# A state-space and expert layer on one core: the opening's loads, first decays and small steps rewritten

## The chip, the cores and the metric

One core of a Trainium2 chip runs the whole program. Its engines are TensorE (PE), VectorE (DVE), ScalarE (ACT), GpSimd (POOL) and SyncE (SP, which here only issues transfers). Each engine runs its own list of instructions in the order written and stops at a wait until a semaphore has been raised; transfers run on 16 DMA engines. The metric is the device time in microseconds of one execution.

## The reference

The input `x` is 8 sequences of 512 tokens with 128 features. The first layer is a selective state-space block, the second a mixture of 16 experts with a capacity. What matters here is the first:

```
x   = layernorm(x);  xn = x * rsqrt(mean(x*x) + 1e-6) * norm_w
x_branch, gate = split(xn @ W_in.T)                       # 256 channels each
xc  = silu(conv1d_4taps(x_branch) + conv_b)
dt  = soft_clamp(softplus(xc @ W_dt.T + b_dt), 0.001, 0.1, 0.5)
Bp  = xc @ W_B.T;  Cp = xc @ W_C.T                        # 16 states
dA  = exp(soft_clamp(dt * -exp(soft_clamp(A_log)), -8, 8, 0.5))   # a tanh inside
for t in range(512):                                      # the scan
    h = h * dA[t] + dt[t] * Bp[t] * xc[t]
    if t % 10 == 0:  h = h * min(20 / norm(h), 1)         # norm over 256 x 16 states
    y[t] = h @ Cp[t] + D_param * xc[t]
out = layernorm(x) + scale * (y * silu(gate)) @ W_out.T   # then x + out, layernorm, experts
```

## The kernel before

Time is cut into windows of 60 tokens (9 windows), and a window into six segments of 10 tokens, since the norm of the state restarts the scan after each tenth step; there are 52 segments, the last one short. A tile of `x` holds 64 tokens (`GRID`, three of them a margin for the convolution) of all 8 sequences: two halves of 64 partitions times four columns of 128 features.

For each window the kernel normalises `x` (statistics on DVE, `ln_in`; powers on POOL, `ln_pool`; the scaled tiles `xx`, the residual, and `xnb`), transposes `xnb` on PE (`turn_x`) into `xnT`, multiplies by four tap matrices per half of the channels (`project_x`, eight matmuls of 488 columns, each recorded as two), makes `xc` (`silu_x` on ACT, `make_xc` on DVE), projects the step size (`project_dt`), B and C (`project_bc`) and the gate (`project_gate`), and makes `dt` on ACT: `exp_dt`, `log_dt`, `clamp_dt` (a tanh) and `scale_dt`. ACT needs a table load for the logarithm and one to come back to tanh.

From `dt` ACT makes the decays in two steps. `steps_tanh(v, half, k0, k1)` runs 32 activations (two halves of the channels times 16 states) for three segments at a time, and `decay` takes an exponential of one of four granules of the 256 rows (0-82, 82-128, 128-210, 210-256) for one segment. Per segment POOL makes the inputs of the scan (`products`, four multiplications), DVE runs four scans (`scan`, one per granule), multiplies by C (`c_mult`) and restarts the state; the norm of the last state goes ACT (`square_last`), PE (`norm_sum`), DVE (`take_norm`), POOL (`root`), DVE (`factor`), PE (`norm_spread`), DVE (`restart`). PE sums the outputs of the segment before (`sum_y`). B and C of a window go out to DRAM and come back spread over all partitions (`store_bc`, `spread_b`, `spread_cp`, `load_cd`, all on SP).

The order of the work is written out by hand in each engine's list. The six segments of a window also carry the preparation of the next two windows in fixed places, window 1 in segments 0 to 5. What lies ahead of segment 0 is the opening. There SP issues all loads on one queue: `W_in`, `conv_w`, `x` as two transfers of 61 rows (L633), `W_dt` (L637), nine small ones up to `Wg` (L646), `W_C`, `W_B`, then a copy of all of `x` into a padded DRAM tensor `xpad` (L651), from which windows 2 to 8 are loaded later. ACT and DVE wait for eleven of these loads at once:

```
act.wait_ge(ld_w, 16 * N_WLOAD)          # L927
dve.wait_ge(ld_w, 16 * N_WLOAD)          # L1366
```

The first decay waits for all 32 tanhs of the first half (`tanh_done`, L947). The tap matrices are made on DVE (L1369, eight multiplications), transposed on PE (L1480, 18 transposes) and copied out of PSUM by DVE and ACT.

Of the kernel before, what the change touches and what calls it, by code (L numbers as in the profile page):

```python
# [5 lines left out]
ALU = mybir.AluOpType  # L6
# [30 lines left out]
def mamba_moe(nc, x, norm_w, W_in, conv_w, conv_b, W_dt, b_dt, W_B, W_C, A_log, D_param, W_out,  # L37
# [28 lines left out]
    with ExitStack() as ctx:  # L66
# [9 lines left out]
        xpad = dram("xpad", (TOK + GRID, DM))  # L76
# [32 lines left out]
        pad = sb("pad", [P, 1])  # L109
        tri = sb("tri", [P, P])  # L110
# [74 lines left out]
        ld_w = sem("ld_w"); ld_bc = sem("ld_bc"); ld_x = sem("ld_x"); ld_xx = sem("ld_xx")  # L185
# [3 lines left out]
        st_pad = sem("st_pad"); st_b = sem("st_b"); st_c = sem("st_c"); st_b0 = sem("st_b0"); st_xx = sem("st_xx")  # L189
# [3 lines left out]
        taps_ready = sem("taps_ready"); wtr_done = sem("wtr_done"); w_ready = sem("w_ready")  # L193
# [24 lines left out]
        N_WLOAD = 11  # L218
# [406 lines left out]
        def _(sp):  # L625

            sp.dma_start(win_n, W_in.rearrange("(k p) c -> p k c", p=P)).then_inc(ld_w, 16)
            sp.dma_start(conv_c[:], conv_w.rearrange("(k p) o t -> p k (o t)", p=P)).then_inc(ld_w, 16)
            xq = x.rearrange("(i q) t m -> q t i m", q=2)

            def load_x_direct(t0, n, j0):
                for q in range(2):
                    sp.dma_start(xt[q * GRID + j0:q * GRID + j0 + n, :, :], xq[q, t0:t0 + n]).then_inc(ld_x, 16)  # L633

            sp.wait_ge(const_dve, 1)
            load_x_direct(0, GRID - 3, 3)
            sp.dma_start(z[:, 10 * P:14 * P].rearrange("p (j c) -> p j c", j=H),  # L637
                         W_dt.rearrange("(j p) c -> p j c", p=P)).then_inc(ld_w, 16)
            sp.dma_start(z[:, 16 * P:18 * P], W_out).then_inc(ld_w, 16)
            sp.dma_start(cbh[:], conv_b.rearrange("(k p) -> p k", p=P), allow_slow_non_contiguous=True).then_inc(ld_w, 16)  # L640
            sp.dma_start(bdt[:], b_dt.rearrange("(k p) -> p k", p=P), allow_slow_non_contiguous=True).then_inc(ld_w, 16)
            sp.dma_start(dpar[:], D_param.rearrange("(k p) -> p k", p=P), allow_slow_non_contiguous=True).then_inc(ld_w, 16)
            sp.dma_start(asc[:], A_log.rearrange("(k p) n -> p k n", p=P)).then_inc(ld_w, 16)
            sp.dma_start(nw[:], norm_w.rearrange("(p o) -> p o", o=1)).then_inc(ld_w, 16)
            sp.dma_start(rs[:], residual_scale.unsqueeze(0).to_broadcast([P, 1])).then_inc(ld_w, 16)
            sp.dma_start(wg_s[:], Wg).then_inc(ld_w, 16)  # L646
            sp.wait_ge(const_dve, 5)
# [88 lines left out]
            sp.wait_ge(xn_ready, 1)  # L736
            load_x_direct(WIN - 3, GRID, 0)
# [11 lines left out]
            sp.wait_ge(st_pad, 32)  # L749
            load_x(2)  # L750
# [28 lines left out]
        def _(pool):  # L779
# [9 lines left out]
            def ln_pool(v, part):  # L789
# [6 lines left out]
                def step(ins):  # L796
                    n[0] += 1
                    ins.then_inc(ln_small, 1)
                    pool.wait_ge(ln_small, LNK * v + n[0])
# [12 lines left out]

            def make_u(v, hf):
                pool.wait_ge(dt_step, 2 * (v + 1))
# [56 lines left out]
            pool.wait_ge(const_dve, 6)  # L871
            for part in range(3):
                ln_pool(0, part)
# [11 lines left out]
            pool.wait_ge(u_done, 2)  # L885
            pool.wait_ge(ld_b0, 16)
            for hf in range(H):
                pool.tensor_tensor(sqb[:, hf * RH:(hf + 1) * RH].rearrange("p (n b) -> p n b", b=B),
                                   cols(u[:, 0], hf)[:, :, 0].unsqueeze(1).to_broadcast([P, NST, B]),
                                   b0b[:], ALU.mult).then_inc(pre_done, 1)  # L890
# [34 lines left out]
        def _(act):  # L925

            act.wait_ge(ld_w, 16 * N_WLOAD)  # L927
# [14 lines left out]
            def decay(G):  # L942
# [3 lines left out]
                if g == 0:  # L946
                    act.wait_ge(tanh_done, 2 * w + (1 if s < HALF else 2))  # L947
# [17 lines left out]
            def norm_x(v):  # L965

                act.wait_ge(ln_small, LNK * (v + 1))
# [23 lines left out]
            def tanh_gate(v, hf):  # L991
                act.wait_ge(g_done, 2 * v + hf + 1)
                if hf == 0:
                    at_least(act, yg_done, SPW * (v - 1))
                act.activation(sgn[:, v % 2, hf, :], bankc((PA, PB)[hf]), ACT.Tanh).then_inc(tg_done, 1)
# [7 lines left out]
            def evac_bc(v):  # L1003
# [11 lines left out]
                if v == 0:  # L1015
                    act.copy(b0s[32:32 + NST, :], grp(ps[32:32 + NST, PB, 0:B * COLS])[:, :, 0]).then_inc(b0_ready, 1)
# [33 lines left out]
            def steps_tanh(v, half, k0, k1):  # L1050
# [11 lines left out]
                if k1 == H * NST:  # L1062
                    ins.then_inc(tanh_done, 1)

            act.wait_ge(wtr_done, 5)
            act.copy(wT[:, 12:16, :].rearrange("p k c -> p (k c)"), ps[:, 3, :])
            act.copy(wT[:, 16:18, :].rearrange("p k c -> p (k c)"), ps[:, 4, 0:2 * P]).then_inc(w_ready, 1)
            evac_xT(0)
# [16 lines left out]
            steps_tanh(0, 1, 0, 9)  # L1085

            for S in range(NSEG):
# [3 lines left out]

                decay(NG * S + 2)
                decay(NG * S + 3)

                if s == 0:
                    if prep:
                        if w == 0:
                            silu_x(v1, 0)
# [25 lines left out]
                if s == 0:  # L1124
# [14 lines left out]

                if s == 2:  # L1140
# [12 lines left out]
                if s == 0:  # L1153
                    steps_tanh(w, 1, 10, 22)
                elif s == 1:
# [3 lines left out]
                    steps_tanh(w, 1, 27, 28)  # L1159
                elif s == 2:  # L1160
# [581 lines left out]
```

## Time and profile before

| | us |
|---|---|
| median of 3 runs (781.96 to 785.38) | 783.05 |
| the profiled execution | 785.19 |
| its span, first to last instruction | 783.4 |

| engine | busy us, share of the span |
|---|---|
| PE | 639.7, 82% |
| DVE | 593.8, 76% |
| ACT | 580.7, 74% |
| POOL | 603.0, 77% |

The span is read in three stretches. The opening runs from 0 to the first scan at 64.4 us, the 52 segments from there to about 633 us, and routing and experts after that. In the segments all four engines are busy more than 90% of the time, so no single one can be named from shares alone; in the opening each waits most of the time. Times below are microseconds from the start of the span.

### The profile page before, as it was taken

How to read it: one execution, taken by the hardware profiler on the slowest of the kernel's cores; microseconds unless marked ns; L12 is line 12 of the kernel's file. 1: busy time of each engine (PE TensorE's matmuls, PEld its weight loads, DVE VectorE, ACT ScalarE, POOL GpSimd, SP SyncE). 2: the span in 40 equal slices, each digit the busy share in tenths (PEclk: the TensorE clock that was granted, in tenths of full speed). 3: DMA queues.
4: the chain of work that ended last, by engine and by line, in shares of the span. 5: the costliest groups of instructions: out<-in, count | busy, mean ns of one | idle time of the engine just before them, and what ended most of it. 6: DMA issues, size and time to landing. Idle time of an engine off the chain costs nothing.

```text
span 783.4 us, 12716 instructions
## 1 busy us (share of the span) xinstructions
PE 639.7 (82%) x3892; PEld 472.2 (60%) x3892; DVE 593.8 (76%) x968; ACT 580.7 (74%) x1215; POOL 603.0 (77%) x600
## 2 busy tenths in 40 slices
PE   0846898989998998999999899899979771586674
PEld 0422666667666665666667666676757761576564
DVE  3435989999999989999999999999987955612211
ACT  0289898999999999999999999999887621322220
POOL 1235989998999999999899999999887830566663
PEclk9977989999999999999999999999977895599997
DMA  3341143134323514432441261343333013144451
GB/s 90 120 147 57 53 161 97 59 111 134 111 57 99 165 49 123 137 100 73 130 146 49 87 190 49 96 129 108 96 86 106 15 41 88 51 136 143 149 170 38
DMA packets 59490, 79.28 MB, mean 101 GB/s; under 512 B 13508, under 2 KB 46350, under 8 KB 59394
## 3 DMA queue, kind: packets, MB, share of 16 engines
q1 hardware_dynamic: 56866, 72.44, 30.9%
q0 software_dynamic: 2560, 6.08, 2.5%
q8 instruction: 29, 0.48, 0.3%
q14 instruction: 35, 0.29, 0.1%
HBM read 66.91 MB, written 13.90 MB: 103 GB/s over the span
## 4 chain that ended last, share of the span: by engine, by line
PE 30%; DVE 18%; POOL 17%; issue 14%; ACT 11%; SPq 3%; another core or an unknown queue 3%; DMA 3%; POOLq 0%; DVEq 0%; ACTq 0%
DVE h L1288 10%; PE ps L1607 9%; POOL h L833 7%; ACT z L1059 5%; PE ps L1503 3%; PE ps L1597 3%; POOL h L847 3%; PE ps L1582 3%; PE ps L577 3%; POOL nrm L858 2%; PE ps L590 2%; ACT ps L951 2%; DMA z<-in_L_ffn_w_dram 2%; DVE bst L1207 2%
## 5 line engine op out<-in xcount | busy, mean ns | idle before, releaser
L1288 DVE TENSOR_TENSOR_SCAN h<-ps,h 128x902 f32<-128x902 f32 x204 | 317.9, 1607 | 20.3 <-ACT ps L951 13.1
L833 POOL TENSOR_TENSOR h<-u,scr 128x640 f32<-128x640 f32 x208 | 298.5, 1468 | 1.7
L1059 ACT ACTIVATE z<-dtb,asc 128x240 f32<-128x240 f32 x576 | 237.5, 486 | 0.3
L1607 PEld LDWEIGHTS ps<-h,ident 128*128 128x128 f32 x1428 | 208.9, 199 | 24.7 <-issue 13.8
L1607 PE MATMUL ps<-h,ident 128*128 128x160 f32 x1428 | 214.8, 310 | 3.5 <-DVE h L1339 3.2
L951 ACT ACTIVATE ps<-z 128x820 f32<-128x820 f32 (+1 forms) x208 | 139.2, 691 | 30.6 <-DVE h L1288 22.7
L1339 DVE TENSOR_TENSOR h<-h,ps 128x800 f32<-128x800 f32 (+4 forms) x161 | 116.4, 725 | 4.9 <-PE ps L1597 4.5
L1597 PE MATMUL ps<-cdg,ones_w 128*128 128x480 f32 x208 | 100.1, 573 | 0.0
L847 POOL TENSOR_TENSOR h<-h,scr 128x800 f32<-128x800 f32 (+1 forms) x52 | 89.7, 1725 | 0.9 <-DVE h L1304 0.7
L1503 PE MATMUL ps<-xnT,wT 128*128 128x488 f32 x144 | 74.2, 631 | 0.8 <-ACT xnT L940 0.8
L858 POOL TENSOR_TENSOR nrm<-s,half_e 8x1 f32<-8x1 f32 x52 | 33.6, 646 | 46.9 <-DVE s L1251 46.8
L961 ACT ACTIVATE sqb<-h 128x208 f32<-128x208 f32 x102 | 44.6, 437 | 18.3 <-DVE h L1288 13.0
L362 POOL DMA_INDIRECT out_dram<-z,sidx x32 | 32.0, 1001 | 28.9 <-DVE z L511 21.2
L1582 PEld LDWEIGHTS ps<-sqb,sel 128*8 128x8 f32 x832 | 27.0, 91 | 44.4 <-ACT sqb L961 39.4
L1588 PEld LDWEIGHTS ps<-ident,fac 8*128 8x128 f32 x104 | 16.2, 193 | 59.0 <-DVE fac L1256 56.1
L1582 PE MATMUL ps<-sqb,sel 128*8 128x32 f32 x832 | 33.7, 195 | 18.1 <-ACT sqb L961 15.5
L854 POOL TENSOR_TENSOR h<-h 128x320 f32<-128x320 f32 x51 | 45.0, 882 | 4.0
L502 DVE TENSOR_SCALAR h<-ps 128x512 f32<-128x512 f32 x16 | 11.0, 689 | 46.8 <-PE ps L577 22.2
L354 POOL DMA_INDIRECT z<-rows_d,gidx x32 | 33.2, 1039 | 15.6 <-issue 9.2
L577 PE MATMUL ps<-z 128*128 128x256 f32 x128 | 35.8, 425 | 10.0 <-DMA z<-in_L_ffn_w_dram 8.6
L1503 PEld LDWEIGHTS ps<-xnT,wT 128*128 128x128 f32 x144 | 27.7, 206 | 23.7 <-issue 18.2
L1523 PE MATMUL ps<-xc,wT 128*128 128x488 f32 x72 | 35.9, 604 | 6.0 <-DVE xc L1235 6.0
(177 smaller groups left out, 840.1 us busy)
## 6 DMA issues: line engine op xcount, KB each, us to landing
scr<-b_d SPq DMA_DIRECT2D x52, 640.0 KB, 4.4
scr<-c_d SPq DMA_DIRECT2D x52, 200.0 KB, 4.3
z<-in_L_ffn_w_dram SPq DMA_DIRECT2D x32, 256.0 KB
xx_d<-xx SPq DMA_DIRECT2D x8, 256.0 KB, 2.2
xxr<-xx_d SPq DMA_DIRECT2D x8, 256.0 KB, 2.7
cdg<-cdg_d SPq DMA_DIRECT2D x52, 37.8 KB
rows_d<-h2b SPq DMA_DIRECT2D x16, 120.0 KB, 2.0
rows_d<-xxr SPq DMA_DIRECT2D x16, 120.0 KB, 2.2
```

Of the source, the lines that this page charges most:

```text
L577: ins = pe.matmul(ps[:, 2 + 2 * q + c // 2, (c % 2) * CAP:(c % 2 + 1) * CAP], w1s[:, k, c * P:(c + 1) * P], xTs[:, q, :], start=True, stop ...
L833: pool.tensor_tensor(o.rearrange("p (n b) t -> p n b t", b=B), us.unsqueeze(1).to_broadcast([P, nn, B, SEG]), bb[:, S % RING, n0 * BS:(n0 ...
L847: pool.tensor_tensor(m, m, cc4[:, S % RING, :].rearrange("p (r t) -> p r t", t=SEG)[:, :, 0:n] .unsqueeze(1).to_broadcast([P, H, NP * B, n ...
L858: pool.tensor_tensor(nrm8[:], s8[:], half_e[:], ALU.pow).then_inc(pow_done, 1)
L951: act.activation(region(G)[:, 0:(r1 - r0) * SLOT].rearrange("p (r c) -> p r c", c=SLOT)[:, :, 1:1 + n], zall[:, r0:r1, SEG * s:SEG * s + n ...
L1059: ins = act.activation(zrow[:, k, :, t0:t1], dtb[:, v % 2, hf, :].rearrange("p (b c) -> p b c", b=B)[:, :, 1 + t0:1 + t1], ACT.Tanh, scale ...
L1288: dve.tensor_tensor_scan(hs, region(G)[:, 0:(r1 - r0) * SLOT], hs, 0.0, ALU.mult, ALU.add).then_inc(gscan, 1)
L1339: dve.tensor_tensor(m, m, ps[:, bk, c0:c0 + (n1 - n0) * BS].rearrange("p (r t) -> p r t", t=SEG)[:, :, 0:n] .unsqueeze(1).to_broadcast([P, ...
L1503: ins = pe.matmul(bankc((PA, PB)[hf]), wT[:, hf * TAPS + k, :], xnT[:, :, k:k + COLS], start=(k == 0), stop=(k == TAPS - 1))
L1582: ins = pe.matmul(ps[0:B, YB, NCOL:NCOL + H * NST], sel[:, b, :], sqb[:, b * H * NST:(b + 1) * H * NST], start=(b == 0), stop=(b == B - 1))
L1597: pe.matmul(ps[:, CBANK[j], 0:(n1 - n0) * BS], ones_w[:], cdg[:, S % 2, n0 * BS:n1 * BS], start=True, stop=True).then_inc(cb_done, 1)
L1607: pe.matmul(ps[:, YB, 0:H * BS], ident[:], hr[:, :, n * B:(n + 1) * B, 0:SEG], start=(n == 0), stop=False)
```

## The change

Loads. SP issues `x` first, each half as a transfer of 48 rows and one of 13; the others follow in a new order. `W_in`, `conv_w`, `norm_w` and `conv_b` are issued from ACT's own queue. The eleven-load semaphore is split (`ld_tap`, `ld_small` for six loads, `ld_wd`, `ld_bc`, `ld_wo`). The tile of window 1 is loaded into `xxr`, the residual's tile, which is not in use before segment 6. `xpad` and the copy into it are gone: windows 2 to 8 are loaded from `x`; the last takes 35 rows where it took 64.

Weights. ACT makes four tap matrices and DVE four, without the factor 0.5, which moves with `norm_w` into a vector `nwh`. PE transposes in four groups with semaphores of their own and the last two after `turn_x(0)`; ACT and DVE copy the groups out as they come.

Small steps. POOL's first normalisation computes what `xnb` needs ahead of what `xx` needs. B and C of window 0 go to a PSUM bank of their own, and DVE, not ACT, copies them out, copies the gate of window 0 out of PSUM into `u` (`keep_gate`), copies `xnT` of window 1, and scales `dt`; the first state is computed on DVE from a column `u0`. The gate's two tanhs of window 0 move from ahead of the first decays to the end of segment 0, and its products to segment 1.

Decays. The tanhs of the first half window stand in four pieces, each ahead of the decay that needs it; the nine tanhs of the second half that stood ahead of segment 0, and more, move into the ends of segments 0 and 1 and into segment 2. Window 1's `silu_x` stands after each of the two squares of segment 0, and all four matmuls of its `project_dt` stand after `norm_spread(1)`.

```diff
-            sp.dma_start(win_n, W_in.rearrange("(k p) c -> p k c", p=P)).then_inc(ld_w, 16)
-            load_x_direct(0, GRID - 3, 3)
+            for q in range(2):
+                for t0, t1 in ((0, 48), (48, GRID - 3)):
+                    sp.dma_start(xt[q * GRID + 3 + t0:q * GRID + 3 + t1, :, :], xq[q, t0:t1]).then_inc(ld_x0, 16)
...
-            sp.dma_start(xpad[0:TOK, :].rearrange("(r k) m -> r (k m)", r=P), ...
+            for q in range(2):
+                sp.dma_start(xxr[q * GRID:(q + 1) * GRID, :, :], xq[q, WIN - 3:WIN - 3 + GRID]).then_inc(ld_x1, 16)
...
             def load_x(v):
+                n = min(GRID, T - t0)
+                    sp.dma_start(xt[q * GRID:q * GRID + n, :, :], xq[q, t0:t0 + n]).then_inc(ld_x, 16)
...
         @block.scalar
-            act.wait_ge(ld_w, 16 * N_WLOAD)
+            act.dma_start(win_n, W_in.rearrange("(k p) c -> p k c", p=P)).then_inc(ld_tap, 16)
+            act.dma_start(conv_c[:], conv_w.rearrange("(k p) o t -> p k (o t)", p=P)).then_inc(ld_tap, 16)
...
+            act.wait_ge(ld_tap, 32)
+            for k in range(TAPS):
+                ins = act.activation(nat[:, k, :], win_n[:, 0, :], ACT.Identity, scale=conv_c[:, 0, k:k + 1])
...
-            evac_bc(0)
             log_dt(0)
             clamp_dt(0)
-            scale_dt(0)
-            tanh_gate(0, 0)
-            tanh_gate(0, 1)
-            steps_tanh(0, 0, 0, 16)
-            evac_xT(1)
-            steps_tanh(0, 0, 16, 32)
+            act.wait_ge(dt_step, 2)
             act.wait_ge(da_zero, 1)
+            steps_tanh(0, 0, 0, 11)
             decay(0)
+            steps_tanh(0, 0, 11, 16)
             decay(1)
-            steps_tanh(0, 1, 0, 9)
...
+                if S == 0:
+                    steps_tanh(0, 0, 16, 27)
                 decay(NG * S + 2)
+                if S == 0:
+                    steps_tanh(0, 0, 27, 32)
                 decay(NG * S + 3)
...
+                if S == 0:
+                    tanh_gate(0, 0)
+                    tanh_gate(0, 1)
+                    steps_tanh(w, 1, 0, 12)
...
         @block.vector
             cap_e(0)
-            norm_x(1)
+            evac_bc()
+            keep_gate(0)
+            keep_gate(1)
+            dve.wait_ge(xT_done, 2)
+            dve.tensor_copy(xnT[:].rearrange("p b t -> p (b t)"), bank(PA)).then_inc(xnT_ready, 1)
+            scale_dt()
...
         @block.tensor
                 norm_spread(S + 1)
+                if S == 0:
+                    project_dt(v1, 0, 0)
+                    project_dt(v1, 1, 0)
                 if s == 0 and prep:
                     project_dt(v1, 0, 1)
                     project_dt(v1, 1, 1)
```

SP at the start of the program; `xt` is the tile of `x`, `win_n` and the other weights lie in `z`. Before:

```order
L627 DMA z<-in_L_attn_W_in_dram 128x4x128
L628 DMA conv_c<-in_L_attn_conv_w_dram 128x2x4
L633 DMA xt<-in_L_attn_x_dram 61x4x128 [waits const_dve]
L633 DMA xt<-in_L_attn_x_dram 61x4x128
L637 DMA z<-in_L_attn_W_dt_dram 128x2x256
L639 DMA z<-in_L_attn_W_out_dram 128x256
```

and now:

```order
L636 DMA xt<-in_L_attn_x_dram 48x4x128
L636 DMA xt<-in_L_attn_x_dram 13x4x128
L636 DMA xt<-in_L_attn_x_dram 48x4x128
L636 DMA xt<-in_L_attn_x_dram 13x4x128
L637 DMA asc<-in_L_attn_A_log_dram 128x2x16
L638 DMA rs<-n_L_attn_residual_scale_dram 128x1
```

The loads of `x` moved ahead of all others and no longer wait for DVE's clearing of the tile; `W_in` and `conv_c` left this queue.

ACT from `dt` to the end of segment 0's first square; `z<-dtb,asc` are the tanhs, `ps<-z` the decays, `sgn` the gate, `sqb` the square. Before:

```order
L1029 ACTIVATE dtb<-dtb 128x976 [waits dt_step]
L995 ACTIVATE sgn<-ps 128x488 [waits g_done,dt_step]
L995 ACTIVATE sgn<-ps 128x488 [waits g_done]
L1059 ACTIVATE z<-dtb,asc 128x8x30 x16
L940 COPY xnT<-ps 128x512 [waits g_done,xT_done]
L1059 ACTIVATE z<-dtb,asc 128x8x30 x16
L951 ACTIVATE ps<-z 128x82x10 [waits tanh_done,da_zero]
L951 ACTIVATE ps<-z 128x46x10
L1059 ACTIVATE z<-dtb,asc 128x8x30 x9
L951 ACTIVATE ps<-z 128x82x10 [waits gscan]
L951 ACTIVATE ps<-z 128x46x10 [waits gscan]
```

and now:

```order
L1041 ACTIVATE dtb<-dtb,spb 128x976 [waits ln_step]
L1076 ACTIVATE z<-dtb,asc 128x8x30 [waits da_zero,dt_step]
L1076 ACTIVATE z<-dtb,asc 128x8x30 x10
L966 ACTIVATE ps<-z 128x82x10 [waits tanh_first]
L1076 ACTIVATE z<-dtb,asc 128x8x30 x5
L966 ACTIVATE ps<-z 128x46x10 [waits tanh_first]
L1076 ACTIVATE z<-dtb,asc 128x8x30 x11
L966 ACTIVATE ps<-z 128x82x10 [waits gscan,tanh_first]
L1076 ACTIVATE z<-dtb,asc 128x8x30 x5
L966 ACTIVATE ps<-z 128x46x10 [waits gscan,tanh_done]
L976 ACTIVATE sqb<-h 128x26x8 [waits nrm_done,gscan]
```

The four decays of segment 0 now stand behind 11, 16, 27 and 32 tanhs, where they stood behind 32, 32, 41 and 41.

PE in segment 0 and the start of segment 1; `ps<-xc,wT` is `project_dt` of window 1, `ps<-h,ident` is `sum_y`, `ps<-sqb,sel` is `norm_sum`. Before:

```order
L1597 MATMUL ps<-cdg,ones_w 128x480 [waits ld_cd0,rs_s]
L1523 MATMUL ps<-xc,wT 128x488 [waits x_read,xc_ready]
L1582 MATMUL ps<-sqb,sel 8x32 [waits sq_done]
L1582 MATMUL ps<-sqb,sel 8x32 x7
L1597 MATMUL ps<-cdg,ones_w 128x400
L1523 MATMUL ps<-xc,wT 128x488 [waits x_read,xc_ready]
L1588 MATMUL ps<-ident,fac 128x8 [waits rec_done]
L1523 MATMUL ps<-xc,wT 128x488 [waits x_read,xc_ready] x2
L1607 MATMUL ps<-h,ident 128x160 [waits h0_ready,cm_done]
```

and now:

```order
L1697 MATMUL ps<-sqb,sel 8x32 [waits sq_done]
L1697 MATMUL ps<-sqb,sel 8x32 x7
L1712 MATMUL ps<-cdg,ones_w 128x400
L1703 MATMUL ps<-ident,fac 128x8 [waits rec_done]
L1635 MATMUL ps<-xc,wT 128x488 [waits x_read,xc_ready] x4
L1722 MATMUL ps<-h,ident 128x160 [waits h0_ready,cm_done]
```

Two of the four matmuls of `project_dt` moved from ahead of `norm_spread` to behind it, in front of `sum_y`.

## Rows read from the trace of the kernel before

**Rows 1.** Chain of waits, opening: start us, us, engine and line

```profile
6.96 5.96 SPq L637
...
16.46 2.44 DMA wg_s<-in_L_ffn_Wg_dram
...
20.88 4.09 PE ps L1480 x18
...
26.58 8.55 PE ps L1503 x16
...
49.57 1.04 ACT sgn L995 x2
```

**Rows 2.** Timeline, opening: start, us, engine line op out<-in xcount [idle before <-releaser]

```profile
1.85 5.06 SPq L633 DMA_DIRECT2D xt<-in_L_attn_x_dram  x2
...
16.54 0.87 DVE L1207 BATCH_NORM_STATS2 bst<-xt 128x6 f32<-128x128 f32 x4 [10.41 <-DMA xt<-in_L_attn_x_dram]
...
18.27 1.05 POOL L804 TENSOR_TENSOR lnp<-lnp,neghalf_e 128x4 f32<-128x4 f32 x1
...
18.92 1.67 DVE L1369 TENSOR_SCALAR z<-z,conv_c 128x128 f32<-128x128 f32 x8 [1.09 <-DMA wg_s<-in_L_ffn_Wg_dram]
...
22.54 1.10 DVE L1228 TENSOR_SCALAR xnb<-xt,lnp 128x128 f32<-128x128 f32 x4
...
24.75 1.06 PE L1491 MATMUL ps<-ident,xnb 128*128 128x128 f32 x4
...
25.85 0.59 ACT L940 COPY xnT<-ps 128x512 f32<-128x512 f32 x1
```

**Rows 3.** Windows: length, busy PE PEld DVE ACT POOL (x), clock, DMA share, GB/s

```profile
3.50:13.50 10.00, 0.00 (x0) 0.00 (x0) 2.32 (x3) 0.00 (x0) 0.00 (x0) 1.00 0.07 20
```

**Rows 4.** DMA issues from 0 to 70: count, KB each, median us to landing

```profile
scr<-b_d SPq DMA_DIRECT2D x4, 640.0 KB, 5.1
...
conv_c<-in_L_attn_conv_w_dram SPq DMA_DIRECT2D x1, 4.0 KB, 2.6
```

**Rows 5.** Timeline of PE: matmuls of 488 columns in segment 0

```profile
71.51 1.99 PE L1523 MATMUL ps<-xc,wT 128*128 128x488 f32 x2 [4.85 <-DVE xc L1235]
...
78.83 1.90 PE L1523 MATMUL ps<-xc,wT 128*128 128x488 f32 x4
```

**Rows 6.** Timeline of ACT and DVE, step size and first tanhs

```profile
39.89 0.67 ACT L1000 ACTIVATE dtb<-ps,bdt 128x488 f32<-128x488 f32 x1 [0.97 <-PE ps L1523]
40.59 0.67 DVE L1241 TENSOR_SCALAR dtb<-dtb 128x976 f32<-128x976 f32 x1 [3.51 <-ACT dtb L1000]
...
43.76 1.28 ACT L1020 ACT_TABLE_LOAD   x1
...
48.52 1.02 ACT L1029 ACTIVATE dtb<-dtb 128x976 f32<-128x976 f32 x1
...
50.50 6.29 ACT L1059 ACTIVATE z<-dtb,asc 128x240 f32<-128x240 f32 x16
```

**Rows 7.** Timeline of SP and POOL: B spread, products of segment 0

```profile
48.41 0.82 SPq L685 DMA_DIRECT2D scr<-b_d  x2
...
56.42 5.69 POOL L833 TENSOR_TENSOR h<-u,scr 128x640 f32<-128x640 f32 x4
```

**Rows 8.** Windows, tanhs to segment 3, and segment 1

```profile
49.50:104.70 55.20, 41.02 (x188) 24.02 (x189) 36.89 (x54) 51.20 (x109) 42.48 (x42) 0.78 0.34 104
...
79.80:90.30 10.50, 10.47 (x64) 6.98 (x62) 9.87 (x12) 8.67 (x17) 9.71 (x9) 1.00 0.21 55
```

**Rows 9.** ACT's waits, 49.5 to 104.8: us in total, times, longest

```profile
ACT sqb L961 <- DVE h L1288: 1.8, 2, 1.6
```

**Rows 10.** Timeline: first scans of segments 0 and 3, decay of 3

```profile
64.44 3.14 DVE L1288 TENSOR_TENSOR_SCAN h<-ps,h 128x902 f32<-128x902 f32 x2 [6.50 <-ACT ps L951]
...
104.72 1.31 ACT L951 ACTIVATE ps<-z 128x820 f32<-128x820 f32 x2
...
105.59 2.04 DVE L1288 TENSOR_TENSOR_SCAN h<-ps,h 128x902 f32<-128x902 f32 x1 [0.63 <-ACT ps L951]
```

More of the change, by code:

```diff
@@ L869, in out_pool @@
                 pool.tensor_tensor(nbias2[:], nmean2[:], rstd2[:], ALU.mult).then_inc(rstd2_done, 1)
[L871 to L873 removed]
+            pool.wait_ge(const_dve, 1)
+            ln_pool_first()
             pool.memset(tri[:], 1.0).then_inc(const_pool, 1)
@@ L1221, in norm_x, with add_norm @@
+                at_least(dve, xT_done, v)
+                for i in range(TILES):
+                    ins = dve.tensor_scalar(xnb[:, i, :], src[:, i, :], lnp[:, 1, i:i + 1], lnp[:, 3, i:i + 1],
+                                            ALU.mult, ALU.add)
+                ins.then_inc(xn_ready, 1)
+            def add_norm(v):
+                src = (xt, xxr)[v]
+                if v == 0:
+                    dve.wait_ge(ln_first, 8)
                 at_least(dve, st_xx, 16 * v)
                 for i in range(TILES):
-                    ins = dve.tensor_scalar(xx[:, i, :], xt[:, i, :], lnp[:, 4, i:i + 1], lnp[:, 2, i:i + 1],
+                    ins = dve.tensor_scalar(xx[:, i, :], src[:, i, :], lnp[:, 4, i:i + 1], lnp[:, 2, i:i + 1],
@@ L1232, in make_xc, with keep_gate, scale_dt @@
+            def keep_gate(hf):
+                dve.wait_ge(g_done, hf + 1)
+                dve.tensor_copy(u[:, 1, hf, :], bankc((PA, PB)[hf])).then_inc(gr_ready, 1)
+            def scale_dt():
+                dve.wait_ge(dt_step, 1)
+                dve.tensor_scalar(dtb[:, 0], dtb[:, 0], 0.0495 / 0.5, 0.0505, ALU.mult, ALU.add).then_inc(dt_step, 1)
             def make_xc(v, hf):
@@ L1424, in _ @@
                 scan(S, 1)
-                if s == 0 and w == 0:
-                    make_xc(v1, 0)
+                if S == 0:
+                    ln_in(2)
+                if S == 1:
+                    make_gate(0, 0)
+                    make_gate(0, 1)
                 scan(S, 2)
@@ L1623, in sum_y @@
                 ins.then_inc(y_done, 1)
+            turn_weights()
             turn_x(0)
-            pe.wait_ge(w_ready, 2)
-            pe.wait_ge(const_dve, 7)
-            pe.wait_ge(asc_s, 4)
-            for hf in range(H):
-                project_x(0, hf)
-            for hf in range(H):
-                project_dt(0, hf, 0)
-                project_dt(0, hf, 1)
+            pe.wait_ge(ld_wo, 32)
+            for k in range(16, 18):
+                ins = turn_w(k, nat[:, k, :])
+            ins.then_inc(wtr_done, 1)
+            pe.wait_ge(w_x0, 1)
+            project_x(0, 0)
+            pe.wait_ge(w_x1, 1)
+            project_x(0, 1)
+            pe.wait_ge(w_rest, 1)
+            project_dt(0, 0, 0)
             project_bc(0, 0)
+            project_dt(0, 1, 0)
+            project_dt(0, 0, 1)
+            project_dt(0, 1, 1)
             project_bc(0, 1)
@@ L1638, in _ @@
             turn_x(1)
+            project_x(1, 0, 0, 2)
             norm_sum(0)
+            project_x(1, 0, 2, 3)
             norm_spread(0)
-            for hf in range(H):
-                project_x(1, hf)
+            project_x(1, 0, 3, 4)
+            project_x(1, 1)
+            pe.wait_ge(const_dve, 6)
+            pe.wait_ge(w_out, 1)
+            for done in (cs_ready, bsb_ready, b0_ready):
+                pe.wait_ge(done, 1)
             pe.wait_ge(rs_s, 4)
```

285 lines of the change are left out of this document (177 added, 108 removed).

## The prediction, made before the changed kernel was run

> **What bounds the kernel now.** I read the page's busy shares first. They name no engine in the 52 segments, where all are above 90%, but the opening is thin: the first scan starts at 64.4 us [rows 10], 8% of the span. So I followed the chain of waits through the opening [rows 1]. Its first 19 us are transfers alone: SP's queue stands still for 6 us while it issues `W_dt`, then walks through the small loads until `Wg` lands at 18.9. What fills the queue is `x`: the two 61-row loads are issued from 1.85 [rows 2], and in the ten microseconds after 3.5 the DMA engines are busy to 0.07, one sixteenth, and move 20 GB/s [rows 3]. DVE gets `x` at 16.54. Then the chain goes through 18 transposes on PE, `project_x`, the step size, the gate, and 32 tanhs; the first scan idles 6.5 us for its decay [rows 1, 6, 10]. From there to segment 3 ACT is the tight engine: 51.2 of 55.2 us busy, and segment 3's third scan still waits 0.63 for the decay that starts at 104.72 [rows 8, 10]. That decay is my milestone. From it on ACT, DVE, PE and POOL carry the same lists as before, and routing and experts are untouched, so what is gained at 104.72 is gained at the end.
>
> **Loads and weights.** A free issue costs SP 0.41 [rows 7], so the fourth piece of `x` goes out at about 2.0. A small load lands 2.6 after its issue [rows 4]. If all 16 engines take the pieces, `x` is there at 4.6. If 13 rows go through one engine like 61, the two pieces' 53 KB take 2.7 us at 20 GB/s [rows 3], the first is issued at 1.2, and `x` is there at 6.5 at the latest. I take 5.9, near the narrow end, as 61 rows are the nearest case.
>
> The Trainium skill has a rule for it (DMA: Bandwidth & Descriptors, Why a DMA increments its semaphore by 16 and not by 1): a transfer runs on the largest number of engines up to 16 that divides its outermost size. The trace agrees for 61, which has no divisor but 1 [rows 3]; by the rule 48 rows get 16 engines and 13 get 13, `x` lands at 4.6, and my sum would be 1.3 better. The same page (Issuing engines are not separate DMA queues) speaks against the second queue: it saves only issue time. By that, ACT's four loads are worth some 1.6 us of SP's queue, and no bandwidth.
>
> After `x`: statistics on DVE 1.3 (16.54 to the end of the aggregation at 17.83), to 7.2. POOL's add and power ended 1.5 after that, at 19.32 [rows 2]; the reordered list has two short operations more ahead of `xnb`, together 2.0, to 9.2, and `xnb` takes 1.10 on DVE, to 10.3. Beside it the weights: `W_in` and `conv_w` are issued by 1.3 and at hand by 4 [rows 4], ACT makes its four tap matrices, DVE its four at 0.21 each after the statistics, to 8.1; PE turns 12 more at 4.09/18 = 0.23 each, to 10.8 [rows 1, 2]. So PE's transposes, not `x`, come last by half a microsecond. `turn_x` 1.06, the copy of `xnT` 0.59, and `project_x` starts at 12.6 where it started at 26.58: **14.0 us** gained. The copies of the weights on ACT and DVE lie beside this.
>
> `project_x` took 8.55 [rows 1]. PE's matmuls of that width run at two rates, two records in 1.99 and four in 1.90 [rows 5]; at these its 16 would take 15.9 or 7.6. As before, PE has been transposing for some microseconds ahead of it, so I keep 8.55, near the fast rate: it ends at 21.15.
>
> **Step size.** In before, 5.43 us pass from there to the second `exp_dt`, which ends at 40.56 [rows 1, 6]. Two of the six matmul records that stood between now run earlier; that saves 0.9, to 25.7: 14.9 gained. Then ACT waited for B and C and copied them, until the table load at 43.76 [rows 6]: 3.2 us, now on DVE and PE beside ACT. The table load follows at once and covers DVE's 0.67 of `cap_e`. That makes 18.1. `scale_dt` goes from 1.02 on ACT to DVE, where the row of the same shape says 0.67 [rows 6]: **18.4**, `dt` at 31.1 for 49.54. Its cover: DVE has until then the three copies, two gate copies and `xnT` of window 1, which end about half a microsecond before. If PE is at its low clock then, the gate comes later and `scale_dt` slips by up to 2.
>
> **Decays and deferred work.** Moving the gate's tanhs and splitting the first 32 brings the first decay forward: 11 tanhs at 6.29/16 = 0.39 [rows 6] and one decay, at 36.3. The scan's other input is later: the spread of B was issued 4.7 after ACT's last copy of it (43.74 to 48.41), lands 5.1 later, and two products take 2.8 [rows 4, 7]; with B copied by 27.0 this gives 39.6. So the first scan starts about 25 us earlier. That is no gain yet, since the third decay comes after 27 tanhs and two decays, near 43, and what ACT put off still has to be done.
>
> So I count ACT's work up to the milestone. In before, 51.2 us were busy between 49.5 and 104.7, 4.0 idle [rows 8]. The list after `dt` is the same set of instructions in another order, less the copy of `xnT` (0.59 [rows 2]), which DVE makes: 50.6. From 31.1, with no idle, segment 3's decay starts at 81.7; with the old 4.0 at 85.7. Of the old idle, 1.8 was waiting for a scan ahead of a square [rows 9], which deferred tanhs now fill. New idle stands behind PE: the eight records of `project_dt` for window 1 all come after `norm_spread(1)`, 3.8 to 8.0 us [rows 5], with 12 tanhs (4.7) as cover; and `sum_y` and `norm_sum` queue behind them. I take 1.9: the decay at 83.6, **21.1** earlier than 104.72. Bounds 19.0 to 23.0.
>
> **What else moves.** The copy of `x` into DRAM goes; nothing waited for its bytes, so its price is nil and its absence a small relief to window 1's load. The last window's 35 rows may run on few engines: 140 KB at 20 GB/s is 7 us, once, for a tile that is wanted a segment later, so nothing, and at the worst 3 if SP's next loads queue behind it.
>
> **Rivals.** (a) The 48-row pieces run narrow as well: all 250 KB at 20 GB/s take 12.5, `x` comes at 15, 9 later than summed, and 12 remains: 773. For it speaks only that one engine did carry 61 rows. (b) The deferred work is not hidden: ACT keeps its old 4.0 of idle and PE, thinner in the opening, costs 2 more ahead of `dt`: 17, or 768. (c) Everything goes well: `x` at 4.6 and no idle on ACT: 24.3, or 761. (d) Slower: PE's clock stays low through the segments. In segment 1 PE is busy 10.47 of 10.50 us with the clock at its high level [rows 8]; at the low level, half of it, such a segment takes some 9 us more. From the third such segment the gain is gone; five would give about 809. Against it: the clock's mean was 0.78 up to segment 3 and 1.00 in segment 1 [rows 8], so it came back as soon as PE was loaded.
>
> **How the numbers follow.** The profiled execution took 785.19; 21.1 off gives 764.1. That execution lies 2.1 above the median of the runs, 783.05, so the times of the rivals, like 764.1, go down by 2.1 for a median: forecast 762, (a) 771, (b) 766, (c) 759, (d) 807. Chances: 759.5 to 765.5 around the forecast 58%; (b) and worse short of (a), 765.5 to 769, 17%; (c) and better 18%; (a) 5%; (d) 2%. The range 757 to 769 leaves out (a), (d) and the far end of (c). A measurement tells about 0.5% (4 us) from no change: faster 0.97, same 0.01, slower 0.02.
>
> **What would show it.** Statistics of `x` on DVE near 6; `project_x` near 12.6; the first tanh near 31, with no table load or copy of B between it and `exp_dt` but the two needed; the first scan near 40; segment 3's third scan near 84.5, behind its decay. If `x` comes near 15, (a) holds; if the tanhs begin on time and that decay comes after 86, (b). The prediction is wrong if a wait that I set beside ACT becomes the last: DVE's list ahead of `scale_dt`, B's way through DRAM, or PE's order in segment 1.

## The result and the profile after

| | us |
|---|---|
| median before (10 runs, 780.13 to 785.75) | 781.79 |
| median after (10 runs, 755.56 to 764.90) | 762.57 |
| ratio after to before, 95% interval | 0.974 (0.971 to 0.977) |
| profiled execution after, its span | 765.61, 763.9 |

The changed kernel is faster by 2.6%. The profiled execution went from 785.19 to 765.61: 19.6 less, where 21.1 had been summed. The median went down by 19.2. The timeline of the changed kernel through the opening (start, duration, engine, line, operation, out<-in, count, idle time before it and what ended it) answers [rows 1, 2, 6]:

```profile
5.88 0.87 DVE L1244 BATCH_NORM_STATS2 bst<-xt 128x6 f32<-128x128 f32 x4 [1.11 <-DMA xt<-in_L_attn_x_dram]
7.98 2.82 PE L1567 MATMUL ps<-ident,z 128*128 128x128 f32 x12 [0.27 <-DVE z L1440]
9.22 1.12 DVE L1266 TENSOR_SCALAR xnb<-xt,lnp 128x128 f32<-128x128 f32 x4 [1.23 <-POOL lnp L812]
10.59 1.06 PE L1600 MATMUL ps<-ident,xnb 128*128 128x128 f32 x4
12.42 7.17 PE L1615 MATMUL ps<-xnT,wT 128*128 128x488 f32 x16 [0.34 <-ACT xnT L951]
23.72 0.67 ACT L1019 ACTIVATE dtb<-ps,bdt 128x488 f32<-128x488 f32 x1 [0.15 <-PE ps L1635]
24.41 1.28 ACT L1037 ACT_TABLE_LOAD   x1
29.17 0.67 DVE L1301 TENSOR_SCALAR dtb<-dtb 128x976 f32<-128x976 f32 x1 [0.56 <-ACT dtb L1041]
29.87 4.36 ACT L1076 ACTIVATE z<-dtb,asc 128x240 f32<-128x240 f32 x11 [0.74 <-DVE dtb L1301]
34.27 0.86 ACT L966 ACTIVATE ps<-z 128x820 f32<-128x820 f32 x1
38.18 3.14 DVE L1360 TENSOR_TENSOR_SCAN h<-ps,h 128x902 f32<-128x902 f32 x2 [0.90 <-POOL h L842]
```

DVE has `x` at 5.88, and from there each step follows the last within about a microsecond. The table load stands directly behind the second `exp_dt`, as B and C no longer lie between. The first scan starts at 38.18 and waits for POOL's products, no longer for its decay.

The same view from segment 0 to segment 3, and the last group of four scans of the program:

```profile
48.78 0.65 DVE L1306 SCALAR_TENSOR_TENSOR xc<-thx,xc 128x488 f32<-128x488 f32 x1
51.26 0.88 POOL L863 TENSOR_TENSOR h<-h 128x320 f32<-128x320 f32 x1
51.38 1.28 DVE L1306 SCALAR_TENSOR_TENSOR xc<-thx,xc 128x488 f32<-128x488 f32 x1
55.31 1.46 POOL L842 TENSOR_TENSOR h<-u,scr 128x640 f32<-128x640 f32 x1
55.63 1.66 DVE L1317 SCALAR_TENSOR_TENSOR sgn<-sgn,u 128x488 f32<-128x488 f32 x1
56.33 1.21 ACT L1019 ACTIVATE dtb<-ps,bdt 128x488 f32<-128x488 f32 x2
56.73 1.88 POOL L842 TENSOR_TENSOR h<-u,scr 128x640 f32<-128x640 f32 x1
57.22 1.92 DVE L1317 SCALAR_TENSOR_TENSOR sgn<-sgn,u 128x488 f32<-128x488 f32 x1
59.06 3.12 DVE L1360 TENSOR_TENSOR_SCAN h<-ps,h 128x902 f32<-128x902 f32 x2
61.12 0.57 ACT L976 ACTIVATE sqb<-h 128x208 f32<-128x208 f32 x1 [3.58 <-DVE h L1360]
84.33 1.42 ACT L966 ACTIVATE ps<-z 128x820 f32<-128x820 f32 x2
599.92 6.17 DVE L1360 TENSOR_TENSOR_SCAN h<-ps,h 128x902 f32<-128x902 f32 x4
```

Segment 3's decay starts at 84.33, 20.39 earlier than in [rows 10]. The last four scans started at 620.31 before and at 599.92 now, again 20.39 earlier: what is gained at the milestone does arrive. That the two agree to the hundredth is chance, as the stretch between them took 513.3 to 517.6 in the runs below. What follows them, mostly routing and experts, took 163.1 of the span before and 164.0 in this execution, and that 0.9 is why the span is shorter by 19.5 only.

One row in this list is out of line. The gate's two products (L1317) take 1.66 and 1.92, and ACT's longest idle time, 3.58 ahead of the square at 61.12, ends with the scan that stood behind them. ACT's waits from 29 to 85 (us in total, times, longest), for [rows 9]:

```profile
ACT sqb L976 <- DVE h L1360: 3.6, 1, 3.6
ACT z L1076 <- DVE dtb L1301: 0.7, 1, 0.7
```

And the stretch from just ahead of the first tanh to segment 3's decay as one window (length, busy time of PE, PEld, DVE, ACT and POOL, clock, DMA share, GB/s), which answers the first of [rows 8]:

```profile
29.10:84.30 55.20, 41.41 (x182) 23.72 (x181) 42.34 (x57) 50.46 (x108) 42.78 (x40) 0.79 0.32 101
```

ACT's work is 50.46; its idle time is 4.74, of which 0.74 lies ahead of the first tanh, so 4.0 from 29.87 on.

### The profile page after: what moved, and what is told of

The parts are those of the page before. It is cut to its first block, busy times and chain, and to the rows that moved or that the text cites. A ratio compares the mean times of both kernels' runs of the same rounds, so it can differ in the third digit from the quotient of the medians.

```text
span 763.9 us, 12724 instructions
## 1 busy us (share of the span) xinstructions
PE 641.5 (84%) x3892; PEld 473.9 (62%) x3892; DVE 601.2 (79%) x972; ACT 580.9 (76%) x1217; POOL 602.4 (79%) x600
## 4 chain that ended last, share of the span: by engine, by line
PE 29%; DVE 19%; POOL 16%; issue 16%; ACT 12%; another core or an unknown queue 4%; DMA 2%; SPq 1%; POOLq 0%; DVEq 0%; ACTq 0%
DVE h L1360 10%; PE ps L1722 9%; POOL h L842 7%; ACT z L1076 6%; PE ps L1615 3%; PE ps L1712 3%; POOL h L856 3%; PE ps L581 3%; PE ps L1697 3%; ACT ps L966 2%; POOL nrm L867 2%; PE ps L594 2%; DVE bst L1244 2%; POOL h L863 1%
## 5 line engine op out<-in xcount | busy, mean ns | idle before, releaser
L976 ACT ACTIVATE sqb<-h 128x208 f32<-128x208 f32 x102 | 44.6, 437 | 19.6 <-DVE h L1360 14.7
L1712 PEld LDWEIGHTS ps<-cdg,ones_w 128*128 128x128 f32 x208 | 33.1, 195 | 8.0 <-issue 5.3
```

Source lines behind the costliest of these rows:

```text
L1712: pe.matmul(ps[:, CBANK[j], 0:(n1 - n0) * BS], ones_w[:], cdg[:, S % 2, n0 * BS:n1 * BS], start=True, stop=True).then_inc(cb_done, 1)
```

## Experiments

Each experiment gives its median, lowest and highest time, and the ratio to runs of the kernel before on the same chip; the position of segment 3's first decay is from the profiled execution of each. A kernel's time moved by up to 9 us from one execution to the next (755.56 to 764.90 for the changed kernel). The profiles show such scatter behind that decay, in work that is the same: 513.3 to 517.6 from it to the last four scans, 159.5 to 164.0 from there to the end. So a shift of 2 or 3 us is read at the decay.

**1. `x` again in two transfers of 61 rows, all else as changed.**

```diff
-                for t0, t1 in ((0, 48), (48, GRID - 3)):
+                for t0, t1 in ((0, GRID - 3),):
...
```

> The changed kernel with x again as two loads of 61 rows; order, second queue and all else as changed. Theory (the opening's gain up to project_x is mostly the narrow load, and what is lost there arrives at the end whole): x moves at 20 GB/s, DVE's statistics start near 14.5 instead of 5.9, the small loads stand behind it in SP's queue, project_x starts near 21 instead of 12.4, and the third scan of segment 3 and the end come 8 to 9 us later: about 771 us, 0.985 of the kernel before. Rival (ACT's idle time up to segment 3 absorbs a late start, since 4.7 us of it are idle): project_x as late, but the end only 4 us later, 767.

Measured: 771.28 (770.16 to 775.49), ratio 0.986 (0.981 to 0.991). Its timeline:

```profile
15.69 0.87 DVE L1244 BATCH_NORM_STATS2 bst<-xt 128x6 f32<-128x128 f32 x4 [10.93 <-DMA xt<-in_L_attn_x_dram]
22.24 6.79 PE L1615 MATMUL ps<-xnT,wT 128*128 128x488 f32 x16 [0.34 <-ACT xnT L951]
93.82 1.43 ACT L966 ACTIVATE ps<-z 128x820 f32<-128x820 f32 x2
```

and its window, beside [rows 3]:

```profile
3.50:13.50 10.00, 1.08 (x4) 0.71 (x4) 1.26 (x1) 1.92 (x5) 0.00 (x0) 1.00 0.10 23
```

With 61 rows the engines move 23 GB/s, near the 20 of [rows 3], and `x` is 9.81 later. 9.49 of that reaches segment 3's decay: almost nothing behind `x` hides it. With pieces of 61 rows the new order of the loads brings `x` only 0.85 earlier (15.69 for the 16.54 of [rows 2]); the shape of the piece is what counts.

**2. Only the split of `x`, in the kernel before.**

```diff
-                    sp.dma_start(xt[q * GRID + j0:q * GRID + j0 + n, :, :], xq[q, t0:t0 + n]).then_inc(ld_x, 16)
...
+                        for a, b in ((0, 48), (48, n)):
+                            sp.dma_start(xt[q * GRID + j0 + a:q * GRID + j0 + b, :, :], xq[q, t0 + a:t0 + b]).then_inc(ld_x, 16)
...
```

> The kernel before with one part alone: each 61-row load of x as one of 48 and one of 13 rows, same place in the one queue, nothing else. Theory (the narrow load held the queue; with it gone the last of the eleven loads lands at about 9.6 instead of 18.9, and everything behind moves up): the tap matrices start near 9.7, the first scan near 55, the end 9 us earlier, 773 us, 0.988. Rival (the deferred order of the tanhs is what pays, an earlier start only lengthens waits behind it): the first scan earlier, the end within 2 us of before, 780.

Measured: 772.45 (771.76 to 772.83), ratio 0.987 (0.983 to 0.991), where the kernel before had 781.72. Its timeline:

```profile
6.05 0.81 DVE L1211 BATCH_NORM_STATS2 bst<-xt 128x6 f32<-128x128 f32 x4
9.96 1.69 DVE L1373 TENSOR_SCALAR z<-z,conv_c 128x128 f32<-128x128 f32 x8 [2.69 <-DMA wg_s<-in_L_ffn_Wg_dram]
17.29 6.79 PE L1507 MATMUL ps<-xnT,wT 128*128 128x488 f32 x16 [1.16 <-ACT xnT L944]
94.30 1.31 ACT L955 ACTIVATE ps<-z 128x820 f32<-128x820 f32 x2
```

This one edit takes segment 3's decay from 104.72 to 94.30, 10.42 of the 20.39. With experiment 1 this divides the gain: about half is the shape in which `x` is loaded (9.49 to 10.42), and the other half, 10.9 from 104.72 to experiment 1's 93.82, is all the rest. The wait for `Wg` (to 9.96) is left here; in the changed kernel DVE makes its tap matrices at 7.08 without it.

**3. All 32 tanhs ahead of the first decay again.**

```diff
...
-            steps_tanh(0, 0, 0, 11)
+            steps_tanh(0, 0, 0, 32)
             decay(0)
-            steps_tanh(0, 0, 11, 16)
             decay(1)
...
-                if S == 0:
-                    steps_tanh(0, 0, 16, 27)
                 decay(NG * S + 2)
-                if S == 0:
-                    steps_tanh(0, 0, 27, 32)
```

> The changed kernel with the 32 tanhs of the first half ahead of the first decay again; the nine of the second half and the gate's stay deferred. Theory (up to segment 3 ACT's list is what counts, but ACT then waits for the scans it has held up): first scan at 43.4 instead of 38.2, the scans of segment 0 end near 51 instead of 46.7, ACT gains 3 to 4 us of idle time, and the end comes 3 to 4 us later, 766. Rival (ACT's work is the same, so the order inside it is worth nothing): first scan as late, third scan of segment 3 and the end within 1 us of the changed kernel, 762.6.

Measured: 767.24 (762.63 to 768.60), ratio 0.978 (0.973 to 0.983). Its timeline:

```profile
42.93 3.14 DVE L1353 TENSOR_TENSOR_SCAN h<-ps,h 128x902 f32<-128x902 f32 x2 [5.78 <-ACT ps L964]
88.23 1.41 ACT L964 ACTIVATE ps<-z 128x820 f32<-128x820 f32 x2
```

The first scan waits 5.78 for its decay, much as in [rows 10], and segment 3's decay comes 3.90 later than in the changed kernel, although the first tanh stood 0.34 earlier here (29.53 for 29.87), ahead of the edit: 4.2 from the first tanh. The same tanhs are made; the split pays because DVE scans while ACT makes the later ones. ACT's waits in this kernel, from 29 to 90:

```profile
ACT sqb L974 <- DVE h L1353: 6.1, 2, 3.6
ACT ps L964 <- DVE h L1353: 1.9, 2, 1.7
```

Against the changed kernel ACT idles 2.5 longer at squares and 1.9 longer at decays, as the scans that it needs start later.

**4. B's and C's copies and `scale_dt` back on ACT.**

```diff
+            act.wait_ge(bc_done, 1)
+            act.copy(b0s[32:32 + NST, :], ...
+            act.copy(bsb[32:32 + NST]...
+            act.copy(cs[:]...
             log_dt(0)
             clamp_dt(0)
+            scale_dt(0)
...
-            evac_bc()
...
-            scale_dt()
```

> The changed kernel with the copies of B and C of window 0 and the scaling of dt on ACT again (the copies ahead of the logarithm's table load). Theory (they lie on ACT's path ahead of the first tanh): the three copies add 1.3 and the scaling 0.3, the first tanh starts at 31.5 instead of 29.9, and the end comes 1.6 us later, about 764. Rival (the matmuls of B and C were the larger part of the 3.2 us that the prediction put here): ACT waits for them as well, the first tanh starts 3 us later, 765.6.

Measured: 765.41 (762.79 to 765.75), ratio 0.978 (0.974 to 0.982). Its timeline:

```profile
30.43 1.02 ACT L1046 ACTIVATE dtb<-dtb 128x976 f32<-128x976 f32 x1
86.04 1.41 ACT L966 ACTIVATE ps<-z 128x820 f32<-128x820 f32 x2
```

Segment 3's decay comes 1.71 later than in the changed kernel. The forecast had 3.5 for these steps (3.2 for the copies, 0.35 for `scale_dt`). In the kernel before ACT had waited 1.99 of those 3.2 for PE:

```profile
42.55 0.55 ACT L1008 COPY cs<-ps 16x480 f32<-16x480 f32 x1 [1.99 <-PE ps L1530]
```

Here B and C are ready, and ACT pays 1.25 for the three copies. So of the 3.5 about 2.0 is owed to PE, which now makes B and C earlier, and the rest to the moves off ACT.

**5. POOL's products of segment 2 wait for the gate's products.** Nothing on DVE or ACT is touched.

```diff
+                if S == 2:
+                    pool.wait_ge(sg_made, 2)
```

> The changed kernel with one wait more: POOL starts the products of segment 2 only when DVE has made both gate products of window 0. Theory (DVE's operations with two inputs in SBUF run slow while POOL works on SBUF: 1.75 us each for the gates here against 0.64 in window 1, where one input is in PSUM): the two gates take 1.3 us instead of 3.5, the third scan of segment 1 starts near 56.9 instead of 59.1, ACT's idle time ahead of the square drops from 3.6 to about 1.4, and segment 3's third scan and the end come about 2 us earlier, 760.5. Rival (the gates are slow for themselves, by their operands): they still take 3.5, POOL is 3 us later for nothing, the end unchanged or later.

Measured: 759.47 (757.02 to 761.62), ratio 0.970 (0.968 to 0.973). Its timeline:

```profile
55.62 1.21 DVE L1319 SCALAR_TENSOR_TENSOR sgn<-sgn,u 128x488 f32<-128x488 f32 x2
56.75 3.12 DVE L1362 TENSOR_TENSOR_SCAN h<-ps,h 128x902 f32<-128x902 f32 x2
57.08 5.71 POOL L844 TENSOR_TENSOR h<-u,scr 128x640 f32<-128x640 f32 x4 [3.27 <-DVE sgn L1319]
58.81 0.59 ACT L978 ACTIVATE sqb<-h 128x208 f32<-128x208 f32 x1 [1.25 <-DVE h L1362]
82.03 1.43 ACT L968 ACTIVATE ps<-z 128x820 f32<-128x820 f32 x2
```

The two products start at the same place, 55.62, and take 1.21 together for 3.50. POOL waits 3.27 and gains 0.84 of it back, as its four products take 5.71 for the 6.55 of the changed kernel:

```profile
53.90 6.55 POOL L842 TENSOR_TENSOR h<-u,scr 128x640 f32<-128x640 f32 x4
```

ACT's wait falls from 3.58 to 1.25 and the decay comes 2.30 earlier, with the first decay in its old place (34.29 for 34.27). So POOL at work is what stretched the gate's products. That their operand `u` lies in SBUF does not make them slow by itself, as it lies there in this kernel too.

**6. Five tanhs ahead of the square on which ACT waits.**

```diff
                         exp_dt(v1, 1)
+                    if w == 0:
+                        steps_tanh(w, 1, 12, 17)
...
-                    if w == 0:
-                        steps_tanh(w, 1, 12, 17)
```

> The changed kernel with five of the deferred tanhs (second half, 12 to 17) moved from behind the logarithm of segment 1 to ahead of its first square, where ACT stands idle for 3.6 us. Theory (ACT's work and idle time up to segment 3 set the time): the idle time drops to 1.6, the third decay of segment 2 comes at about 69.3 instead of 71.3, segment 3's third scan and the end 2 us earlier, 760.6. Rival (PE, at its low clock from 74.6 to 84.9, or DVE is the bound by segment 3): third scan of segment 2 earlier, that of segment 3 within 0.7 us, end unchanged.

Measured: 761.93 (760.33 to 765.51), ratio 0.975 (0.973 to 0.978). Its timeline:

```profile
60.77 0.57 ACT L976 ACTIVATE sqb<-h 128x208 f32<-128x208 f32 x1 [1.67 <-DVE h L1360]
82.06 1.31 ACT L966 ACTIVATE ps<-z 128x820 f32<-128x820 f32 x2
```

The wait falls by 1.9 and the decay comes 2.27 earlier, of which 0.40 was there at the first decay already (33.87 for 34.27), ahead of the edit; that leaves 1.9. The scan for which the square waits starts no sooner by the edit (58.71 for 59.06), so the five tanhs filled the wait. The idle time was on the path. The median moved by 0.6 only, so at the end of the run this edit is not told from none.

**7. Both edits.**

The edits of 5 and 6 together.

> Both of the edits before: POOL's wait and the five tanhs moved. Theory: ACT's idle time up to segment 3 falls from 4.7 us to about 1.2, segment 3's third scan and the end come 3 to 3.5 us earlier than in the changed kernel, 759.2, about 0.970 of the kernel before. Rival (after 2 us the bound is PE's low clock or DVE): no more than the better of the two alone.

Measured: 757.72 (756.13 to 761.15), ratio 0.970 (0.967 to 0.973); segment 3's decay at 80.54, 3.79 earlier than in the changed kernel, of which 0.79 was there at the first decay (33.48 for 34.27), ahead of both edits.

**8. The four loads of ACT's queue on SP, behind `x`.**

```diff
-            act.dma_start(win_n, W_in...
-            act.dma_start(conv_c[:], conv_w...
-            act.dma_start(nw[:], norm_w...
-            act.dma_start(cbh[:], conv_b...
+            sp.dma_start(win_n, W_in...
+            sp.dma_start(conv_c[:], conv_w...
+            sp.dma_start(nw[:], norm_w...
+            sp.dma_start(cbh[:], conv_b...
```

> The changed kernel with ACT's four loads (W_in, conv_w, norm_w, conv_b) on SP's queue, right behind the four pieces of x. Theory (the second queue saves issue time alone): W_in and conv_w go out 1.8 us later, all loads behind them on SP too; the tap matrices on ACT wait until about 6, PE's last transpose and project_x come 0.5 to 1.5 us later, and the end likewise, about 763.5. Rival (the second queue also moves bytes beside the first): x is on chip earlier without W_in beside it, project_x as early as now or earlier, and the end unchanged; or, if loads serialise, project_x 3 us later.

Measured: 762.88 (756.33 to 764.34), ratio 0.975 (0.972 to 0.978). Its timeline:

```profile
4.68 0.81 DVE L1244 BATCH_NORM_STATS2 bst<-xt 128x6 f32<-128x128 f32 x4
7.02 3.98 PE L1567 MATMUL ps<-ident,z 128*128 128x128 f32 x16 [7.02 <-ACT z L936]
12.20 6.79 PE L1615 MATMUL ps<-xnT,wT 128*128 128x488 f32 x16 [0.55 <-ACT xnT L951]
58.62 0.60 ACT L976 ACTIVATE sqb<-h 128x208 f32<-128x208 f32 x1 [1.67 <-DVE h L1360]
```

With `W_in` and the other three loads behind it on one queue, `x` is there at 4.68 or sooner (DVE did not wait for it). The 1.2 are lost again at PE's transposes, which wait for ACT's tap matrices, as `W_in` and `conv_w` now come later. `project_x` starts at 12.20, which is no difference: it starts between 11.88 and 12.46 in the profiles of the other kernels with the changed kernel's loads. The time is that of the changed kernel.

One row of this run bears on what follows. From the first tanh on its lists are those of the changed kernel, yet ACT's wait at the square of segment 1 is 1.67 where it was 3.58, its whole idle time from the first tanh to segment 3's decay is 2.1 where it was 4.0, and that decay comes at 81.83. In segment 0 `norm_sum` took 0.63 for 1.00 (the granted clock from 45 to 50 was 0.83 for 0.73), the second `make_xc` took 0.66 for 1.28, and the scans of segment 1 start at 50.66 for 52.59. So the size of this idle time is not fixed by the lists.

**9 and 10. The changed kernel and the one with both edits, on one chip.** Experiment 7 had not been run beside the changed kernel.

> The changed kernel as it is, to have its time on the same chip as the next kernel. Theory: 762.5 us, first decay of segment 3 between 81.8 and 84.4 us and ACT's wait ahead of the square of segment 1 between 1.7 and 3.6 us, since runs of kernels that differ nowhere before that place showed both. Rival, that the kernel with both edits only met a quicker chip: this one comes at 758 to 759 as well.

> The changed kernel with both edits (POOL's products of segment 2 wait for the gate's products, and five tanhs stand ahead of the square of segment 1), beside the changed kernel itself. Theory, that the gate's products beside POOL's cost ACT the 3.6 us: 758, some 4 us below the changed kernel on this chip. Rival, that the difference came from the chip: within 1.5 us of it.

Measured: the changed kernel 762.57 (757.22 to 764.74), ratio 0.974 (0.970 to 0.978); with both edits 760.45 (757.09 to 762.65), ratio 0.973 (0.969 to 0.976). The decay in the changed kernel:

```profile
83.74 1.42 ACT L966 ACTIVATE ps<-z 128x820 f32<-128x820 f32 x2
```

and in the one with both edits:

```profile
80.41 1.31 ACT L968 ACTIVATE ps<-z 128x820 f32<-128x820 f32 x2
```

ACT's wait at squares in the latter, from 29 to 85:

```profile
ACT sqb L978 <- DVE h L1362: 0.2, 1, 0.2
```

The wait at the square is 0.2 for 3.6, and the decay is 3.33 earlier, of which 0.28 was there at the first decay (33.36 for 33.64). Counted from the first decay the two edits are worth 3.0 at the milestone in this pair of profiles and 3.0 in the first. The median is 2.1 better here and 4.9 in experiment 7: between theory and rival, and the two intervals of this pair overlap. That the whole run is faster by as much is likely, but not shown.

## Why the prediction came out as it did

**Loads: right in time, with another cause.** 5.9 was taken for `x`, 5.88 measured. The reason given, that the 13-row pieces might go through few engines, is not what experiment 8 shows: with the same pieces and the other loads behind them `x` was there by 4.68, and 13 rows through one engine would have made it 6.5 by the forecast's own sum. That is near the 4.6 which had been worked out beside the rule of the Trainium skill (DMA: Bandwidth & Descriptors, Why a DMA increments its semaphore by 16 and not by 1). What makes up the 1.2 is the four loads of the second queue, of which `W_in` is by far the largest (256 KB); they were not tried one by one. The same page of the Trainium skill (Issuing engines are not separate DMA queues) says that transfers from different engines interleave on the same DMA engines, and the runs agree: 5.88 beside them, 4.68 without. What `x` at 4.68 would be worth by itself is not shown, as experiment 8 lost it again where `W_in` came later; the second queue as a whole was worth nothing that shows. PE's transposes came last, as forecast, but not apart from `x`: at 7.98 they wait for DVE's tap matrices, and DVE makes these after the statistics of `x`. Rival (a) is out, and the 35-row load does not hold SP up: its next issue follows within 0.1 us, at 416.95.

**To `project_x`: right in time.** 12.6 forecast, 12.42 measured.

**`project_x` itself: too long.** 8.55 had been kept from [rows 1]; it took 7.17 here and 6.79 in eight of the other runs, experiment 2 among them, where PE had done the same transposes as before. The fast rate of [rows 5] times 16, 7.6, was the better estimate. The row of before was a slow case, not the operation's price; why it was slow no run shows.

**Step size: right.** The second `exp_dt` ended at 24.39, 1.3 earlier than summed, and `project_x`, which ended 1.6 earlier than summed, is the reason; from there to the first tanh 5.5 passed, where 5.4 had been summed. Experiment 4 shows what that sum stands on: not the copies alone, but mostly PE, which has B and C ready. DVE had 0.56 to spare ahead of `scale_dt`, as forecast.

**First scan and decays: right in kind.** The first decay ended at 35.13 (36.3 forecast), the first scan started at 38.18 (39.6), the third decay at 41.99 (43): all early by about the 1.2 that `dt` was. The scan's late input was POOL's products, as forecast, but these start right behind `root` of the first state (at 35.09) without a wait for B's way through DRAM, which the forecast had put ahead of them. Experiment 3 puts the split at 4.2.

**ACT's work: right.** 50.6 forecast, 50.46 measured.

**ACT's idle time: wrong, and this is the step that failed.** The prediction said of the old wait ahead of a square that "deferred tanhs now fill" it, and then "New idle stands behind PE", 1.9. The old wait, 1.57 of it at the square of segment 0, did go. The new one did not stand behind PE: `exp_dt` at 56.33 waited for nothing, though `project_dt` did come as a block behind `norm_spread` (5.42 us from 50.33). The idle time was 4.0, and 3.58 of it stood at the square of segment 1, behind DVE. The gate's products had been moved there, and the forecast gave that move no price: in the kernel before they read the gate from PSUM, and now they read `u`, a copy in SBUF, while POOL runs the products of segment 2. In the kernel before POOL was at work beside them too, and two took 1.23:

```profile
49.67 2.40 POOL L817 TENSOR_TENSOR u<-dtb,xc 128x488 f32<-128x488 f32 x2 [15.25 <-issue]
50.18 1.23 DVE L1245 SCALAR_TENSOR_TENSOR sgn<-sgn,ps 128x488 f32<-128x488 f32 x2 [6.86 <-ACT sgn L995]
```

The stretch of the products is 2.3 of the 3.58 (experiment 5). The rest, 1.25, varies: experiment 8 had a whole wait of 1.67 with its products at 2.93. In that execution the idle time was 2.1, near the forecast's 1.9, with the same wait behind it and not the forecast's.

The rows of the changed kernel from 55.31 to 57.22, two of POOL and two of DVE, show how. POOL's operation runs to 56.77; the first product starts at 55.63 and ends at 57.29, 0.52 after POOL's. The next operation of POOL is stamped 56.73 but takes 1.88 for about 1.45, and ends at 58.61; the second product ends at 59.14, 0.53 after that. A product alone takes 0.6 (experiment 5). By these figures each waits out the other's instruction and then runs at about its own speed; this is read from the stamps, while experiment 5 shows the cause. The Trainium skill has this rule (SBUF — State Buffer, Who interferes with whom): a VectorE instruction with two inputs in SBUF and a GpSimd instruction that reads SBUF share a port, and the one that comes second waits until the first has ended. The trace agrees, and the scan at 59.06, which reads one input from PSUM, took 3.12 beside POOL, where one in the kernel before took 3.13 (at 71.37) with POOL idle. By that rule the diff alone gave the warning: the operand moved from PSUM to SBUF.

**The sum.** From 31.1 the forecast put the decay at 83.6; it came at 84.33, for the tanhs began 1.2 earlier, the idle time was 2.1 longer and the work 0.14 less. Two errors of opposite sign, in terms that have nothing to do with each other, left 0.7: that part of the hit is luck. So is part of the median's, 762.57 for 762: the forecast started from a median before of 783.05 (3 runs), which came out at 781.79, and the median fell by 19.2, not 21.1. The idle time lay at the end of its bounds (0 to 4.0). Rival (b), which kept the old 4.0 of idle, was right on that point and wrong on the slower PE ahead of `dt`. (c) needed no idle time at all, which experiment 10 comes close to (1.0). For (d) the profile shows nothing: the clock's mean in the window is 0.79 for 0.78 before, and 0.97 in both kernels from there to the last four scans.

## What to carry to other kernels

Take the price of an operation from several rows of its kind, and not from the one at its old place. When a diff moves an operand from PSUM to SBUF or an operation to another segment, look at what GpSimd does there: a product with two inputs in SBUF took 0.6 alone and up to 1.9 beside a busy GpSimd here. Follow the sum to a milestone that the trace shows, compare kernels there, and take off what they differ by ahead of the edit; the end of the run scatters by more than most edits are worth.

## What the runs showed of the hardware that was not expected

A product of 0.6 us became 1.66 and 1.92 beside GpSimd, and the same held for `make_xc` at 51.38 (1.28 for 0.65) beside one short GpSimd operation that ended at 52.14, 0.52 before it did. In experiment 8 the order was the other way round: `make_xc` started first, at 50.08, and took 0.66, and the same GpSimd operation, from 50.29, took 1.19 for 0.88.

A second issuing queue made the first transfers later, not earlier: `x` at 5.88 with the weights beside it (5.83 to 6.00 in all profiles with these loads) and by 4.68 ahead of them.

The stretch from the last four scans on, with the same instructions in all variants of the changed kernel, took from 159.5 us (experiment 8) to 164.0 (the first profile). The mean granted clock in it was 0.84 in the shortest and 0.80 in the longest; what sets the length was not tried.
